# Splitting the last head's weighted sums, norm, FFN and output transfer into two groups of queries

**Profile.** How to read it: one execution, slowest core, us unless ns; L and a number is a source line. 1 busy time by engine, 2 the same in 40 slices (tenths; PEclk the granted TensorE clock), 3 DMA queues, 4 the chain that set the end, 5 groups by cost and what they waited for, 6 DMA issues and landing times.

```text
span 160.7 us, 3152 instructions; the slowest of 8 cores (159.9 to 160.9 us)
## 1 busy us (share of the span) xinstructions
PE 150.9 (94%) x1065; PEld 126.3 (79%) x1068; DVE 111.8 (70%) x345; ACT 64.4 (40%) x146; POOL 75.6 (47%) x100
## 2 busy tenths in 40 slices
PE   7899998899998899998999999999999999998990
PEld 2257796456667899987999999999999999898470
DVE  1672796998668766969688899966876687625622
ACT  3046176756434324334371342744442443244020
POOL 3644746358866609295997056798252000000200
PEclk9999999999999999999999999999999999999998
DMA  3989992126858104896758935625990000000001
GB/s 73 240 143 310 306 314 60 34 61 135 188 140 186 18 0 96 198 200 169 166 107 178 202 76 139 147 55 110 204 202 14 4 0 4 0 0 0 0 0 34
DMA packets 11716, 18.14 MB, mean 113 GB/s; under 512 B 2235, under 2 KB 7206, under 8 KB 11701
## 3 DMA queue, kind: packets, MB, share of 16 engines
q1 hardware_dynamic: 11701, 17.95, 47.2%
HBM read 8.12 MB, written 1.89 MB: 62 GB/s over the span
## 4 chain that ended last, share of the span: by engine, by line
PE 78%; DVE 11%; POOL 3%; DMA 3%; issue 2%; ACT 1%; SPq 0%; DVEq 0%
PE PS L1151 22%; PE PS L1090 10%; PE PS L1114 8%; PE PS L1062 8%; PE PS L1168 7%; PE PS L965 6%; DVE early L841 3%; DMA X<-in_x 3%; PE PS L1130 3%; PE PS L1002 2%; DVE rt L826 2%; PE PS L959 1%; PE PS L1101 1%; PE PS L1136 1%; PE PS L989 1%
## 5 line engine op out<-in xcount | busy, mean ns | idle before, releaser
L1151 PE MATMUL PS<-early,XN 128*128 128x264 f32 (+7 forms) x256 | 45.6, 312 | 0.0
L841 DVE TENSOR_TENSOR early<-PS,early 128x231 f32<-128x231 f32 (+6 forms) x112 | 32.8, 293 | 11.8 <-PE PS L1101 7.1
L1151 PEld LDWEIGHTS PS<-early,XN 128*128 128x128 f32 x256 | 37.4, 191 | 1.9
L654 ACT ACTIVATE early<-PS 128x496 f32<-128x496 f32 (+1 forms) x48 | 20.6, 502 | 20.4 <-PE PS L1114 20.4
L965 PE MATMUL PS<-filler 128*128 128x512 bf16 x68 | 19.4, 421 | 1.3 <-POOL filler L432 1.1
L638 ACT ACTIVATE early<-PS 128x264 f32<-128x264 f32 x16 | 6.3, 391 | 35.3 <-PE PS L1101 35.3
L1090 PE MATMUL PS<-QS,KS 128*128 128x264 f32 (+3 forms) x96 | 19.6, 305 | 0.0
L826 DVE SCALAR_TENSOR_TENSOR rt<-PS,b_all,rope_k 128x512 f32<-128x512 f32 x24 | 16.7, 743 | 1.5 <-PE PS L1062 1.5
L1114 PE MATMUL PS<-QB,KB 67*128 67x232 f32 (+15 forms) x128 | 17.2, 274 | 0.2 <-DVE QB L856 0.2
L1114 PEld LDWEIGHTS PS<-QB,KB 67*128 67x128 f32 (+1 forms) x128 | 15.7, 190 | 1.2 <-DVE QB L856 0.6
L1168 PE MATMUL PS<-VO,Y 128*88 128x130 f32 x96 | 15.3, 283 | 0.5 <-ACT Y L661 0.5
(11 more groups left out here) (121 smaller groups left out, 233.8 us busy)
## 6 DMA issues: line engine op xcount, KB each, us to landing
KS<-parts_k SPq DMA_DIRECT2D x48, 128.0 KB, 2.4
rope_k<-in_rope_k SPq DMA_DIRECT2D x2, 1024.0 KB, 13.6
q_scratch<-parts_q SPq DMA_DIRECT2D x12, 132.0 KB, 2.5
QS<-q_scratch SPq DMA_DIRECT2D x6, 264.0 KB, 4.3
rt<-in_w SPq DMA_DIRECT2D x4, 256.0 KB, 6.2
KS<-rt SPq DMA_DIRECT2D x8, 128.0 KB, 2.4
QB<-q_scratch SPq DMA_DIRECT2D x3, 264.0 KB, 4.9
rope_q<-in_rope_q SPq DMA_DIRECT2D x1, 528.0 KB, 10.5
```

The costliest lines, as they stand in the source:

```text
L654: act.activation(PT[:, h % 2, PART_START[part]:PART_START[part] + n], PS[:, bank_of(h, part), 0:n], ACT.Exp).then_inc(exps_ready, 1)
L841: dve.tensor_tensor(place, PS[:, bank_of(h, part), start:start + cols_of(b)], place, ALU.max).then_inc(max_steps, 1)
L1151: done = pe.matmul(PS[:, Y_BANK, b * PITCH:NQ], XN[:, b, :], PT[:, h % 2, col:col + cols_of(b)], start=(b == 0), stop=(b == PARTS[2][-1][0]))
```

**Starting point.**

| | before |
|---|---|
| time, median of 3 runs | 165.15 us (164.95 to 165.17) |
| the profiled execution's own time | 163.72 us |
| its span, slowest of 8 cores | 160.9 us (cores 159.9 to 160.9) |
| granted TensorE clock, mean | 1.000 (other cores 0.995 to 1.000) |
| busy in the span: PE, DVE, ACT, POOL | 94%, 70%, 40%, 47% |
| chain that ended last: PE, DVE, POOL, DMA | 78%, 11%, 3%, 3% |
| PE busy, 149 to 157 us of the span | 8.00 of 8.00 us |
| filler in that stretch, L965 | 17 matmuls, 3.67 us; 2 more, 0.43 us |

**Task.**

```python
def _L0_ffn_ref(x, W_r, W_k, W_v, mu_r, mu_k):
    x_prev = jnp.concatenate([jnp.zeros((B, 1, C), x.dtype), x[:, :-1, :]], axis=1)
    xr = mu_r * x + (1.0 - mu_r) * x_prev
    xk = mu_k * x + (1.0 - mu_k) * x_prev
    r = jax.nn.sigmoid(xr @ W_r.T)
    return r * (jnp.square(jax.nn.relu(xk @ W_k.T)) @ W_v.T)

def _L0_attn_ref(x, wq, bq, wk, bk, wv, bv, wo, bo):        # 16 heads of 64
    q, k, v = heads(x @ wq.T + bq), heads(x @ wk.T + bk), heads(x @ wv.T + bv)
    q, k = _rope(q, k)
    attn = softmax(where(causal, -inf, q @ k.T) / math.sqrt(DK), axis=-1)
    return merge(attn @ v) @ wo.T + bo

x = x + 0.5 * _L0_ffn_ref(_layernorm(x), ...)               # x is (2, 1024, 128), float32
x = x + _L0_attn_ref(_layernorm(x), ...)
x = x + 0.5 * _L0_ffn_ref(_layernorm(x), ...)               # the same FFN weights again
```

**Modification.** Tiles 0 and 1 (176 queries) are the early group, tile 2 (88 queries) the last one. Each has its own sums (another PSUM bank for the last), copy, product, norm, keys, gates, values, halving, residual addition and output transfer. The output of head 14 moves ahead of all sums of head 15. Of the filler matmuls 6 are left of 19. The tile order of the operands' copies and the engines that make them change too: ScalarE copies tiles 1 and 0, VectorE tile 2. The diff without its constants, the name of a semaphore and unchanged context in VectorE's loop; `rows` is `slice(0, QT)` still, and `EARLY_TILES`, `LAST_TILE`, `EARLY_Q`, `LAST_Y_BANK` are 2, 2, 176 and 4:

```diff
--- before.py
+++ after.py
@@ -424,8 +428,10 @@
                     stack_keys(h)
 
             sp.wait_ge(residual_updated, 4)
-            sp.dma_start(out, XQ[:, :, :]).then_inc(output_stored, 16)
-            sp.wait_ge(output_stored, 16)
+            sp.dma_start(out[:, 0:EARLY_TILES, :], XQ[:, 0:EARLY_TILES, :]).then_inc(output_stored, 16)
+            sp.wait_ge(residual_updated, 5)
+            sp.dma_start(out[:, LAST_TILE, :], XQ[:, LAST_TILE, :]).then_inc(output_stored, 16)
+            sp.wait_ge(output_stored, 32)
 
         @block.gpsimd
         def _(pool):
@@ -539,12 +545,13 @@
                     pool.wait_ge(xq_loaded, 16)
                     pool.tensor_tensor(XQ[:, :, :], XQ[:, :, :], bo[:, :].unsqueeze(1).to_broadcast([QT, QTILES, E]),
                                        ALU.add).then_inc(xq_ready, 1)
-            cols = slice(0, QTILES)
-            pool.wait_ge(variances_ready, 2 * TILES + QTILES)
-            pool.tensor_tensor(var_eps[0:QT, cols], mv[0:QT, cols, 1], eps[0:QT, cols], ALU.add).then_inc(var_eps_ready, 1)
-            pool.wait_ge(var_eps_ready, 7)
-            pool.tensor_tensor(rstd[0:QT, cols], var_eps[0:QT, cols], neg_half[0:QT, cols],
-                               ALU.pow).then_inc(rstd_ready, 1)
+            for k, cols in enumerate((slice(0, EARLY_TILES), slice(LAST_TILE, QTILES))):
+                pool.wait_ge(variances_ready, 2 * TILES + cols.stop)
+                pool.tensor_tensor(var_eps[0:QT, cols], mv[0:QT, cols, 1], eps[0:QT, cols],
+                                   ALU.add).then_inc(var_eps_ready, 1)
+                pool.wait_ge(var_eps_ready, 7 + k)
+                pool.tensor_tensor(rstd[0:QT, cols], var_eps[0:QT, cols], neg_half[0:QT, cols],
+                                   ALU.pow).then_inc(rstd_ready, 1)
 
         @block.scalar
         def _(act):
@@ -699,15 +706,26 @@
                 if h == H - 1:
 
                     act.activation(warm[:, :], eps[0:1, 0:1], ACT.Sigmoid)
-            copy_weighted(H - 1)
-
-            act.wait_ge(transposed, 7)
-            act.activation(XT3[:, 1 + QT:1 + NQ], PS[:, 0, QT:NQ], ACT.Copy).then_inc(operands_copied, 1)
+            act.wait_ge(weighted_ready, H)
+            act.wait_ge(outputs_ready, H - 2)
+            act.activation(Y[:, (H - 1) % 2, 0:EARLY_Q], PS[:, Y_BANK, 0:EARLY_Q], ACT.Copy).then_inc(weighted_copied, 1)
+            act.wait_ge(weighted_ready, H + 1)
+            act.activation(Y[:, (H - 1) % 2, EARLY_Q:NQ], PS[:, LAST_Y_BANK, EARLY_Q:NQ],
+                           ACT.Copy).then_inc(weighted_copied, 1)
+
+            for k, t in enumerate((1, 0)):
+                act.wait_ge(transposed, 7 + k)
+                act.activation(XT3[:, 1 + t * QT:1 + (t + 1) * QT], PS[:, 5 if t == 0 else 0, t * QT:(t + 1) * QT],
+                               ACT.Copy).then_inc(operands_copied, 1)
             act.wait_ge(keys_ready, 4)
-            act.activation(KA3[:, :], PS[:, 1, 0:NQ], ACT.Relu).then_inc(relu_ready, 1)
+            act.activation(KA3[:, 0:EARLY_Q], PS[:, 1, 0:EARLY_Q], ACT.Relu).then_inc(relu_ready, 1)
+            act.wait_ge(keys_ready, 5)
+            act.activation(KA3[:, EARLY_Q:NQ], PS[:, 7, EARLY_Q:NQ], ACT.Relu).then_inc(relu_ready, 1)
             act.wait_ge(gates_ready, 4)
-            act.activation(X3[:, :, :], PS[0:QT, 2, 0:QTILES * E].rearrange("p (t e) -> p t e", e=E),
+            act.activation(X3[:, 0:EARLY_TILES, :], PS[0:QT, 2, 0:EARLY_TILES * E].rearrange("p (t e) -> p t e", e=E),
                            ACT.Sigmoid).then_inc(sigmoids_ready, 1)
+            act.wait_ge(gates_ready, 5)
+            act.activation(X3[:, LAST_TILE, :], PS[0:QT, 0, LAST_TILE * E:QTILES * E], ACT.Sigmoid).then_inc(sigmoids_ready, 1)
 
         @block.vector
         def _(dve):
@@ -919,32 +938,53 @@
                 dve.scalar_tensor_tensor(out=XQ[:, t, :], in0=bank[:, 0:E], scalar=recip[:, (H - 1) % 2, t:t + 1],
                                          in1=XQ[:, t, :], op0=ALU.mult, op1=ALU.add).then_inc(outputs_added, 1)
 
-
-            rows = slice(0, QT)
-            for t in range(QTILES):
-                dve.wait_ge(outputs_added, QTILES * (H - 1) + t + 1)
-                dve.bn_stats(bn[rows, t, :], XQ[:, t, :]).then_inc(tile_stats_ready, 1)
-            for t in range(QTILES):
-                dve.wait_ge(tile_stats_ready, 2 * TILES + t + 1)
-                dve.bn_aggr(mv[rows, t, :], bn[rows, t, :]).then_inc(variances_ready, 1)
+            def measure_last(tiles):
+                for t in tiles:
+                    dve.wait_ge(outputs_added, QTILES * (H - 1) + t + 1)
+                    dve.bn_stats(bn[rows, t, :], XQ[:, t, :]).then_inc(tile_stats_ready, 1)
+                for t in tiles:
+                    dve.wait_ge(tile_stats_ready, 2 * TILES + t + 1)
+                    dve.bn_aggr(mv[rows, t, :], bn[rows, t, :]).then_inc(variances_ready, 1)
+
+            def normalize_last(t):
+                dve.tensor_scalar(X3[:, t, :], XQ[:, t, :], mv[rows, t, 0:1], rstd[rows, t:t + 1],
+                                  ALU.subtract, ALU.mult).then_inc(normalized, 1)
+
+            def halve(tiles, n, bank):
+                dve.wait_ge(sigmoids_ready, n)
+                dve.wait_ge(ffn_values_ready, n)
+                dve.scalar_tensor_tensor(out=X3[:, tiles, :],
+                                         in0=PS[0:QT, bank, tiles.start * E:tiles.stop * E]
+                                         .rearrange("p (t e) -> p t e", e=E), scalar=0.5,
+                                         in1=X3[:, tiles, :], op0=ALU.mult, op1=ALU.mult).then_inc(halves_ready, 1)
+
+            def add_residual(tiles, n):
+                dve.wait_ge(halves_ready, n)
+                dve.tensor_tensor(XQ[:, tiles, :], XQ[:, tiles, :], X3[:, tiles, :],
+                                  ALU.add).then_inc(residual_updated, 1)
+
+            early_tiles, last_tile = slice(0, EARLY_TILES), slice(LAST_TILE, QTILES)
+            for t in range(EARLY_TILES):
+                add_last(t)
+            measure_last(range(EARLY_TILES))
+            add_last(LAST_TILE)
+            measure_last((LAST_TILE,))
             dve.wait_ge(rstd_ready, 7)
             dve.tensor_scalar(rstd[0:1, 0:1], rstd[0:1, 0:1], first[:, :], None, ALU.mult).then_inc(first_scaled, 1)
-            for t in (1, 2, 0):
-                if t == 0:
-                    dve.wait_ge(first_scaled, 1)
-                dve.tensor_scalar(X3[:, t, :], XQ[:, t, :], mv[rows, t, 0:1], rstd[rows, t:t + 1],
-                                  ALU.subtract, ALU.mult).then_inc(normalized, 1)
-            dve.wait_ge(transposed, 8)
-            dve.tensor_copy(XT3[:, 1:1 + QT], PS[:, 5, 0:QT]).then_inc(first_operands_copied, 1)
-            dve.wait_ge(relu_ready, 4)
-            dve.tensor_tensor(KA3[:, :], PS[:, 1, 0:NQ], KA3[:, :], ALU.mult).then_inc(key_acts_ready, 1)
-            dve.wait_ge(sigmoids_ready, 4)
-            dve.wait_ge(ffn_values_ready, 4)
-            dve.scalar_tensor_tensor(out=X3[:, :, :],
-                                     in0=PS[0:QT, 3, 0:QTILES * E].rearrange("p (t e) -> p t e", e=E), scalar=0.5,
-                                     in1=X3[:, :, :], op0=ALU.mult, op1=ALU.mult).then_inc(halves_ready, 1)
-            dve.wait_ge(halves_ready, 4)
-            dve.tensor_tensor(XQ[:, :, :], XQ[:, :, :], X3[:, :, :], ALU.add).then_inc(residual_updated, 1)
+            normalize_last(1)
+            dve.wait_ge(first_scaled, 1)
+            normalize_last(0)
+            dve.wait_ge(rstd_ready, 8)
+            normalize_last(LAST_TILE)
+            dve.wait_ge(transposed, 9)
+            dve.tensor_copy(XT3[:, 1 + EARLY_Q:1 + NQ], PS[:, 6, EARLY_Q:NQ]).then_inc(last_operands_copied, 1)
+            for n, (cols, bank) in enumerate(((slice(0, EARLY_Q), 1), (slice(EARLY_Q, NQ), 7))):
+                dve.wait_ge(relu_ready, 4 + n)
+                dve.tensor_tensor(KA3[:, cols], PS[:, bank, cols], KA3[:, cols], ALU.mult).then_inc(key_acts_ready, 1)
+            halve(early_tiles, 4, 3)
+            add_residual(early_tiles, 4)
+            halve(last_tile, 5, 5)
+            add_residual(last_tile, 5)
 
         @block.tensor
         def _(pe):
@@ -1153,8 +1193,21 @@
                 if parts[-1] == 2:
                     done.then_inc(weighted_ready, 1)
 
+            def weigh_last(blocks, begin, end, bank, last):
+
+                for part in range(3):
+                    pe.wait_ge(exps_ready, score_no(H - 1, part) + 1)
+                    for b, start in PARTS[part]:
+                        if b not in blocks or b * PITCH >= end:
+                            continue
+                        q = max(begin, b * PITCH)
+                        col = PART_START[part] + start + extra(b) + q - b * PITCH
+                        done = pe.matmul(PS[:, bank, q:end], XN[:, b, :], PT[:, (H - 1) % 2, col:col + end - q],
+                                         start=(b == 0), stop=(b == last))
```

(80 more changed lines are left out.)

**Outcome.** Faster: a run takes 1.3% less time than it did.

| | before | after |
|---|---|---|
| time, median of 4 runs each | 165.16 us (164.95 to 165.68) | 163.03 us (162.44 to 163.81) |
| ratio, 95% interval | | 0.9869 (0.9821 to 0.9918) |
| the profiled execution: time, slowest span | 163.72, 160.9 us | 163.81, 162.0 us |
| span of cores whose clock was granted in full (0.999 or more) | median 160.5 us (58 cores) | median 159.25 us (16 cores) |
| time less the slowest core's span | median 2.52 us (1.98 to 3.38, 19 executions) | median 1.78 us (1.74 to 1.82, 4 executions) |

The figures of before in the last two rows are from the runs beside the experiments, which took 165.29 us in the median. In 20 of these 23 executions one to five of the eight cores have a mean granted clock of 0.975 to 0.99 and a span mostly 1 to 2.5 us above the others, and the slowest core is then nearly always one of them.

What follows compares the result with a forecast made beforehand. It took the kernel as TensorE-bound up to the last head, then latency-bound in one chain. Gains of 1.0 us (early start) and about 0.7 (norm), less FFN and VectorE costs, summed to about 1.4 less: 163.75 us, 163.0 to 164.7.

Steps and rivals of the forecast that it cites:

- the last transfer's landing: End of the kernel: the forecast's last term, the smaller last transfer, which may give 0.2 of its 2.5 us back.
- Starting the early sums 1.0 us sooner: Head of the last chain: output of head 14 goes first, early sums follow, shorter copy starts near 146.85 instead of 147.85.
- The narrow passes: Early sums of the last head: eight of twelve passes at a floor of 0.11 us; all twelve estimated at 1.4 us.
- the start of the copy: Copy of Y in the last head: shorter, starting near 146.85 us instead of 147.85, 1.0 us sooner.
- The last tile's sums: TensorE in the last head: sixteen late passes, about 1.75 us, end near 149.05, making the last tile's output later.
- The early FFN matmuls 1.75 us sooner: After the norm: first FFN matmul at 152.3 us instead of 154.04, though VectorE must serve the last tile before the early norm.
- one tile less of additions and statistics: Norm of the early pair: one tile of additions and statistics saved, about 0.7 us.
- every step wait for all three tiles: Chain from last weighted sums through copy, output, norm, FFN and transfer before the change: each step waits for all three tiles.
- FFN and four VectorE operations: First FFN matmul to first halving 3.3 us instead of 3.2; four VectorE operations instead of two add about 0.4 to 1.17.
- The last transfer gives 0.2 us back: Output at the end: the last transfer is a third the size and may give back 0.2 of its 2.5 us.
- The way to a slower kernel: Norm and FFN: TensorE idles, clock falls to half, the FFN's 3.1 us of matmuls doubles, 166.8 us; slower given 0.06.

**Why the prediction was right in direction and wrong in size.**

**The main cause.** The change made the kernel 2.1 us faster (165.16 to 163.03 us, ratio 0.9869, 0.9821 to 0.9918). About 1.1 us come from the chain behind the last head, where two thirds of the queries now run ahead through norm and FFN: counted from the end of the head's second scores, in the median of the 8 cores, the last output issue moved from 16.75 to 15.67 us and the end of the span from 19.20 to 18.09 (by 1.5 us on even-numbered cores, by 0.5 to 0.7 on odd ones). Another 0.7 us come from behind the kernel's last instruction, where the time ran on for 2.52 us before and for 1.78 after, because two pages of code (pieces of an engine's instruction stream, which come by DMA) that used to be fetched there now come earlier. The remaining 0.3 us are not resolved; which core has the low clock, and whether it is an even or an odd one, changes from one execution to the next. The forecast was 1.4 us, all of it from the chain; its direction and its main mechanism held. That the time still fell at the low end of the range, 163.0 us, is partly luck, since two misses of opposite sign met: the chain gave 0.3 us less than was forecast, and what came on top of it the forecast did not have at all.

**The step that failed: the sum ended with the last transfer's landing.** It held every term up to there and nothing behind, as if what follows the last instruction were the same for both kernels. That term, put at nothing, measured 0.7 us. Two runs show that it has to do with the length of the instruction streams and not with the last head. With nothing changed but the 17 last filler matmuls of the old kernel cut into 34 halves, the old kernel took 164.46 us instead of 165.29 (ratio 0.9941, 0.9910 to 0.9972), with every step of the last stretch at its old place, and what lies behind the span fell from 2.52 to 2.02 us. With all its filler cut in halves, TensorE's 16 KB page came at 146 to 149 us on every core, and what lies behind the span fell from 2.59 to 2.05 us on that chip. With VectorE's 8 KB page early as well, as in the changed kernel and two variants of it (a single output transfer, and 24 empty waits in VectorE's stream), 1.74 to 1.79 us are left. The profiled executions show that the time waits for the page: on the slowest core of the old kernel TensorE's page landed at 163.96 us and the time was 163.72; with the last filler halved VectorE's page landed at 165.20 and the time was 164.96; with all filler halved these were 165.49 and 165.25. The difference is 0.24 us each time. In the changed kernel no page comes that late, and the time ends 1.78 us behind the last instruction. The Trainium skill, "Runtime: NRT & Kernel Launch", "Instruction fetch mechanics", says that an engine's sequencer fetches its next page through its own DMA queue while it executes, in blocks of 16 KiB, at a cost that is mostly hidden. The 16 KB packets on TensorE's queue agree; the cost, here 0.7 us of 165, does not hide at the end of the program, and VectorE's page was 8 KB, not 16; where the two differ, the packets decide.

**Starting the early sums 1.0 us sooner: right.** The first reciprocal moved from 7.12 to 6.12 us behind the second scores. The narrow passes were priced at 0.11 us each, and the start of the copy, priced at 146.85 us, stood at 146.84 on core 1. The last tile's sums, priced to end at 149.05 us, ended at 149.30.

**The early FFN matmuls 1.75 us sooner: too much, 1.49 us.** The forecast took off 1.0 us for the earlier start and 0.7 for one tile less of additions and statistics; of the 0.7 only 0.49 came. It named the reason, VectorE's work on the last tile, but put nothing in the sum for it: VectorE, which works in order, took the last tile's reciprocal, addition and statistics ahead of the early norm. The early rstd, the factor of the norm, was ready at 150.49 us and taken up at 151.13. (The forecast also has every step wait for all three tiles, which the additions before did not: the first started at 148.79 us, 0.4 us before the third product ended.) With sums, copy and output in one group again and the rest left in two, the keys started only 0.36 us later than in the changed kernel, though the early tiles' output came 0.91 us later, and the last output issue was 0.36 us later too. So the split of the sums is worth a third of the 1.08 us that the last issue gained, and the split of norm and FFN, whose first group needs neither the last tile's addition nor its statistics, the other two thirds.

**FFN and four VectorE operations: nearly right.** First key matmul to first halving went from 3.21 to 3.36 us (forecast: 3.2 to 3.3), first halving to last issue from 1.17 to 1.43 us, 0.26 more where 0.4 were forecast.

**The last transfer gives 0.2 us back: neither.** From last issue to end of span even cores gained 0.4 us and odd cores lost 0.3 to 0.6, a gain of 0.03 us over all in the median. On the odd cores VectorE's 8 KB page arrived in the middle of the output's packets (at 158.5 us on core 1, the second transfer issued at 157.38), one packet ended right behind it, and it landed 1.0 us after the others. With 24 waits that wait for nothing in VectorE's stream, the page came at 151 us and odd cores ended 2.1 us behind the issue instead of 3.0. This loss stands against the gain on the odd cores, one of which was the slowest core in three of the four executions.

**The way to a slower kernel, a TensorE that idles in the norm and has its clock halved, did not come.** TensorE idled more during the norm (busy 2.23 of 3.00 us from 149 to 152 on core 1, where the old kernel had 3.00), but the granted clock stayed at 1.00, which is the 2.4 GHz level, through the norm and the FFN; view of the stretches 149 to 152, 152 to 155 and 155 to 157 us of core 1 after (sum of the stretch, then busy us of PE, PEld, DVE, ACT and POOL, then the granted clock):

```profile
149.00:152.00 3.00, 2.23 (x12) 1.11 (x12) 2.02 (x11) 0.30 (x2) 1.51 (x4) 1.00 0.00 0
152.00:155.00 3.00, 2.79 (x21) 2.33 (x22) 1.10 (x4) 1.00 (x4) 0.24 (x1) 1.00 0.03 5
155.00:157.00 2.00, 1.06 (x10) 0.84 (x8) 1.10 (x4) 0.65 (x2) 0.00 (x0) 1.00 0.00 0
```

**What to carry to other kernels.**

When the last stretch of a kernel is split into groups, follow the in-order engine that serves both: the early group runs ahead only as far as that engine does not have to take the late group's work first, and an earlier start of one producer (here 0.9 us) may arrive as 0.4 us. Compare the time less the slowest core's span as well as the spans; when it differs between two kernels, look at the instruction packets in the DMA queues around the end, since any edit that changes the length of a stream can move a page of code, and here 0.5 to 0.7 us came or went in the median with no link to what the edit was for.

**What the runs showed of the hardware.**

- Pages of code have a visible place and price. TensorE's come as 16 KB packets, VectorE's last one as an 8 KB packet. Behind the end of the program they lengthened the time by 0.7 us in the median and by up to 1.6 us (3.38 against 1.78 us); with both early, the 10 executions of three kernels had less than 0.1 us of scatter there (1.73 to 1.82 us). In the three profiled executions with a page behind the last instruction of the slowest core, its landing stood 0.24 us above the time each time, for a 16 KB page of TensorE as for an 8 KB page of VectorE.
- One 8 KB page in the way of a 44 KB output cost 1.0 us: core 1's last packet ended at 159.19 us, 0.45 us behind the one before it, and landed at 160.07 instead of 159.07. Even cores of the same execution saw the page right behind their last packet and lost nothing.
- Where exactly TensorE's page is asked for was not found. In the kernel before it started 1.05 to 1.8 us behind the end of the span, on the five cores that show it. With the stream longer by 34 entries (17 matmuls and their weight loads) it started 1.0 to 1.6 us behind the end on five cores and 2.7 to 5.4 us ahead of it on three; with 142 entries more, 14.1 to 14.4 us ahead of it on all eight.
